# Triangular inverse of a delta-rule chunk: the merges to 64 and to 128 computed on 32x32 and 64x64 blocks

### What is the reference?

```python
def step(S, inp):
    qt, kt, vt, gt, bt = inp
    S = S * jnp.exp(gt)[..., None, None]
    v_adj = (vt - jnp.einsum('bhk,bhkv->bhv', kt, S)) * bt[..., None]
    S = S + kt[..., None] * v_adj[..., None, :]
    o = jnp.einsum('bhk,bhkv->bhv', qt, S)
    return (S, o)
```

### What was edited?

The merge to 32 (l = 0) stays as it was. In the merge to 64 (l = 1) each product is that of a 32x32 block, two for every chunk and head, and in the merge to 128 (l = 2) that of one 64x64 block. The blocks stand at partitions 0, 32, 64 or 96 and their products are written to the partitions where they belong. The results fill blocks that were zero, so they are copied into tf and tt, and the additions and the products with the identity go. In the merge to 64 VectorE copies the new block of tf and one of tt for both chunks together, and ScalarE the other block of tt; the other block of tf, which nothing reads later, is not made. The masks of l = 1 and l = 2 become one, so one of the mask stages of GpSimd in every group goes. The waits are arranged anew: the second merge starts when all results of the first are in, and its `lev_t` waits for both engines' Y.

For each group the merges to 64 and 128 have 40 matmuls of 128 columns and 3 of 512 before, and 40 of 32 columns and 16 of 64 columns after.

```diff
-PACK16 = (("ident16", (P,)), ("never16", (HG, P)), ("masks16", (4, P)), ("unit16", (2 * HG, BLK)),
+PACK16 = (("ident16", (P,)), ("never16", (HG, P)), ("masks16", (3, P)), ("unit16", (2 * HG, BLK)),
...
+    masks = masks[:2] + [masks[2] | masks[3]]
     c["masks16"] = np.stack([-m.astype(np.float16) for m in masks], axis=1)
...
-conv.1.5.2 jac.0.14 expand.0 conv.1.5.3 silu.1.2 pj.1.6.0 mask.0.3 split.16 pj.1.6.1 split.17 turn.0 plus_one.0
+conv.1.5.2 jac.0.14 expand.0 conv.1.5.3 silu.1.2 pj.1.6.0 split.16 pj.1.6.1 split.17 turn.0 plus_one.0
...
-        mneg = [sb(f"mneg{n}", [P, 2, HG, P], F16) for n in range(4)]
+        mneg = [sb(f"mneg{n}", [P, 2, HG, P], F16) for n in range(3)]
...
+        merged = {0: (), 1: [(slice(s, s + 32), slice(s + 32, s + 64)) for s in (0, 64)], 2: [(slice(0, 64), slice(64, P))]}
...
                 def lev_y(f, q, l):
+                    pe.wait_ge(g_mask, f * 4 + (2, 4, 4)[l])
+                    if l == 0:
+                        pe.wait_ge(d_tt, f + 1)
+                        pe.wait_ge(d_a, f * 2 + 2)
+                        pe.wait_ge(d_tb, f * 2 + 2)
+                    if l == 1:
+                        for s, n in ((d_T, 2 * f + 1), (a_T, f + 1), (d_TT, 3 * f + 1), (a_TT, 3 * f + 1)):
+                            pe.wait_ge(s, n)
+                    if l == 2:
+                        for s, n in ((d_T, 2 * f + 2), (d_TT, 3 * f + 2), (a_TT, 3 * f + 2)):
+                            pe.wait_ge(s, n)
                     for c in range(2):
-                        pe.wait_ge(g_mask, f * 6 + 2 * l + 2)
-                        if l == 0:
-                            pe.wait_ge(d_tt, f + 1)
-                            pe.wait_ge(d_a, f * 2 + 2)
-                        else:
-                            pe.wait_ge((d_T, a_T)[c], f * 2 + l)
-                            if c == 0:
-                                pe.wait_ge(d_TT, f * 3 + l)
+                        bk = (FA, FB)[c]
                         for h in range(HG):
-                            ins = pe.matmul((FA, FB)[c][:, h * P:(h + 1) * P], mneg[l + 1][:, c, h, :], tf[:, c, h, :],
-                                            start=True, stop=True)
+                            if l == 0:
+                                ins = pe.matmul(bk[:, h * P:(h + 1) * P], mneg[1][:, c, h, :], tf[:, c, h, :],
+                                                start=True, stop=True)
+                            for a, b in merged[l]:
+                                w = b.stop - b.start
+                                ins = pe.matmul(bk[b, h * w:(h + 1) * w], mneg[2][a, c, h, b], tf[a, c, h, a],
+                                                start=True, stop=True)
                         ins.then_inc(p_y, 1)
 
                 def lev_t(f, q, l):
-                    for c in range(2):
-                        pe.wait_ge((d_y, a_y)[c], f * 3 + l + 1)
-                        if l:
-                            pe.wait_ge((d_TT, a_TT)[c], f * 3 + l)
-                        else:
-                            pe.wait_ge(d_tb, f * 2 + 2)
-                        if c == 0 and l:
-                            pe.wait_ge(a_TT, f * 3 + l)
-                        if l < 2:
+                    if l == 0:
+                        for c in range(2):
+                            pe.wait_ge((d_y, a_y)[c], f * 3 + 1)
                             bk = (FC, FB)[c]
                             if c:
                                 pe.matmul(bk, ident16, tf[:, c].rearrange("p h t -> p (h t)"),
@@ -660,15 +666,40 @@
                                                 start=(c == 0), stop=True, skip_group_check=(c > 0))
                             ins.then_inc(p_T, 1)
                             if c == 1:
-                                pe.wait_ge(d_T, f * 2 + l + 1)
-                        bk = (FA, FC)[c]
-                        if c:
-                            pe.matmul(bk, ident16, tt[q][:, c].rearrange("p h t -> p (h t)"),
-                                      start=True, stop=True, skip_group_check=True)
-                        for h in range(HG):
-                            ins = pe.matmul(bk[:, h * P:(h + 1) * P], yl[:, c, h, :], tt[q][:, c, h, :],
-                                            start=(c == 0), stop=True, skip_group_check=(c > 0))
-                        ins.then_inc(p_TT, 1)
+                                pe.wait_ge(d_T, f * 2 + 1)
+                            bk = (FA, FC)[c]
+                            if c:
+                                pe.matmul(bk, ident16, tt[q][:, c].rearrange("p h t -> p (h t)"),
+                                          start=True, stop=True, skip_group_check=True)
+                            for h in range(HG):
+                                ins = pe.matmul(bk[:, h * P:(h + 1) * P], yl[:, c, h, :], tt[q][:, c, h, :],
+                                                start=(c == 0), stop=True, skip_group_check=(c > 0))
+                            ins.then_inc(p_TT, 1)
+                    if l == 1:
+                        pe.wait_ge(d_y, f * 3 + 2)
+                        pe.wait_ge(a_y, f * 3 + 2)
+                        a, b = merged[1][0]
+                        for c in range(2):
+                            for h in range(HG):
+                                n = c * HG + h
+                                ins = pe.matmul(FC[b, n * 32:(n + 1) * 32], tt[q][b, c, h, b], yl[b, c, h, 0:32],
+                                                start=True, stop=True)
+                        ins.then_inc(p_T, 1)
+                        for bk, (a, b) in ((FB, merged[1][1]), (FA, merged[1][0])):
+                            for c in range(2):
+                                for h in range(HG):
+                                    n = c * HG + h
+                                    ins = pe.matmul(bk[a, n * 32:(n + 1) * 32], yl[b, c, h, 0:32], tt[q][b, c, h, b],
+                                                    start=True, stop=True)
+                            ins.then_inc(p_TT, 1)
+                    if l == 2:
+                        a, b = merged[2][0]
+                        for c in range(2):
+                            pe.wait_ge((d_y, a_y)[c], f * 3 + 3)
+                            for h in range(HG):
+                                ins = pe.matmul((FA, FC)[c][a, h * 64:(h + 1) * 64], yl[b, c, h, 0:64], tt[q][b, c, h, b],
+                                                start=True, stop=True)
+                            ins.then_inc(p_TT, 1)
...
                 def lev_y(f, q, l):
                     act.wait_ge(p_y, f * 6 + 2 * l + 2)
-                    act.activation(flat(yl[:, 1]), FB, ACT.Copy).then_inc(a_y, 1)
+                    if l == 0:
+                        act.activation(flat(yl[:, 1]), FB, ACT.Copy).then_inc(a_y, 1)
+                    else:
+                        w = 32 * l
+                        rows = slice(0, P) if l == 1 else slice(64, P)
+                        act.activation(yl[rows, 1, :, 0:w], FB[rows, 0:HG * w].rearrange("p (h t) -> p h t", t=w),
+                                       ACT.Copy).then_inc(a_y, 1)
 
                 def lev_t(f, q, l):
-                    if l < 2:
-                        act.wait_ge(p_T, f * 4 + 2 * l + 2)
+                    if l == 0:
+                        act.wait_ge(p_T, f * 3 + 2)
                         act.activation(flat(tf[:, 1]), FB, ACT.Copy).then_inc(a_T, 1)
-                    act.wait_ge(p_TT, f * 6 + 2 * l + 2)
-                    act.activation(flat(tt[q][:, 1]), FC, ACT.Copy).then_inc(a_TT, 1)
+                        act.wait_ge(p_TT, f * 6 + 2)
+                        act.activation(flat(tt[q][:, 1]), FC, ACT.Copy).then_inc(a_TT, 1)
+                    if l == 1:
+                        a, b = merged[1][1]
+                        act.wait_ge(p_TT, f * 6 + 3)
+                        act.activation(tt[q][a, :, :, b], FB[a, 0:2 * HG * 32].rearrange("p (c h t) -> p c h t", c=2, t=32),
+                                       ACT.Copy).then_inc(a_TT, 1)
+                    if l == 2:
+                        a, b = merged[2][0]
+                        act.wait_ge(p_TT, f * 6 + 6)
+                        act.activation(tt[q][a, 1, :, b], FC[a, 0:HG * 64].rearrange("p (h t) -> p h t", t=64),
+                                       ACT.Copy).then_inc(a_TT, 1)
...
                 def lev_y(f, q, l):
                     dve.wait_ge(p_y, f * 6 + 2 * l + 1)
-                    dve.tensor_copy(yl[:, 0], heads(FA)).then_inc(d_y, 1)
+                    if l == 0:
+                        dve.tensor_copy(yl[:, 0], heads(FA)).then_inc(d_y, 1)
+                    else:
+                        w = 32 * l
+                        rows = slice(0, P) if l == 1 else slice(64, P)
+                        dve.tensor_copy(yl[rows, 0, :, 0:w],
+                                        FA[rows, 0:HG * w].rearrange("p (h t) -> p h t", t=w)).then_inc(d_y, 1)
 
```

(26 more changed lines are left out.)

### What does the profiler show before the change?

How to read it: one execution, slowest core, us unless ns; L and a number is a source line. 1 busy time by engine, 2 the same in 40 slices (tenths; PEclk the granted TensorE clock), 3 DMA queues, 4 the chain that set the end, 5 groups by cost and what they waited for, 6 DMA issues and landing times. The chain is left out here.

```text
span 415.2 us, 7986 instructions; the slowest of 8 cores (405.5 to 415.2 us)
## 1 busy us (share of the span) xinstructions
PE 377.0 (91%) x3027; PEld 309.0 (74%) x3027; DVE 237.4 (57%) x464; ACT 239.8 (58%) x500; POOL 257.8 (62%) x224
## 2 busy tenths in 40 slices
PE   3789889999999999999999987949999999898993
PEld 3788787998779977797568637748878887556782
DVE  1575657287744787645453266628555775455534
ACT  3786428953577445864345514577767866446660
POOL 0585859768794799944770831945959854332432
PEclk9999659999999999999999999969999999999998
DMA  7999140300008500390004508997797964000001
GB/s 158 330 299 245 35 124 2 103 2 2 2 0 232 164 2 2 104 276 3 2 2 125 172 8 193 292 303 220 224 267 189 232 111 151 2 0 2 0 2 51
DMA packets 11702, 48.08 MB, mean 116 GB/s; under 512 B 1296, under 2 KB 1808, under 8 KB 9872
## 3 DMA queue, kind: packets, MB, share of 16 engines
q1 hardware_dynamic: 11664, 47.57, 40.9%
HBM read 47.04 MB, written 0.52 MB: 115 GB/s over the span
## 5 line engine op out<-in xcount | busy, mean ns | idle before, releaser
L523 PE MATMUL bank<-xh,w_high 128*128 128x256 f32 x192 | 63.0, 328 | 4.3 <-POOL w_low L1079 1.7
L523 PE MATMUL bank<-xl,w_high 128*128 128x256 f32 x192 | 56.8, 296 | 0.0
L523 PE MATMUL bank<-xh,w_low 128*128 128x256 f32 x192 | 56.7, 295 | 0.0
L1079 POOL TENSOR_TENSOR w_low<-wp,w_high 128x512 fp32r<-128x512 f32 x32 | 40.4, 1280 | 18.8 <-ACT w_high L801 18.8
L1579 POOL TENSOR_TENSOR rot<-rot 128x1024 f32<-128x1024 f32 (+1 forms) x16 | 29.4, 1845 | 34.3 <-DVE rot L1494 34.3
L523 PEld LDWEIGHTS bank<-xh,w_high 128*128 128x128 f32 x192 | 38.9, 203 | 5.8 <-issue 4.0
L523 PEld LDWEIGHTS bank<-xl,w_high 128*128 128x128 f32 x192 | 39.4, 205 | 0.5 <-issue 0.5
L523 PEld LDWEIGHTS bank<-xh,w_low 128*128 128x128 f32 x192 | 39.3, 205 | 0.0
L736 PE MATMUL bank<-wo,at 128*128 128x512 f32 x64 | 33.5, 618 | 0.2 <-DVE at L1043 0.2
L1079 POOL TENSOR_TENSOR w_low<-wz,w_high 128x512 fp32r<-128x512 f32 x16 | 20.3, 1278 | 20.4 <-ACT w_high L801 20.3
L989 DVE CAST tc<-bank 128x128 f16<-128x128 f32 x56 | 16.2, 289 | 21.0 <-PE bank L617 20.2
(11 more groups left out here) (261 smaller groups left out, 1147.1 us busy)
## 6 DMA issues: line engine op xcount, KB each, us to landing
wp<-in_W_qkv SPq DMA_DIRECT2D x8, 512.0 KB, 13.1
wp<-in_W_qkv SPq DMA_DIRECT2D x4, 1024.0 KB, 14.1
wz<-in_W_z SPq DMA_DIRECT2D x4, 1024.0 KB, 9.9
wo<-in_W_out SPq DMA_DIRECT2D x4, 1024.0 KB, 10.1
wkq<-in_w_kc_q SPq DMA_DIRECT2D x4, 768.0 KB, 10.0
wkv<-in_WgT SPq DMA_DIRECT2D x6, 512.0 KB, 7.3
wp<-in_WqT SPq DMA_DIRECT2D x6, 512.0 KB, 7.9
wkv<-in_WuT SPq DMA_DIRECT2D x5, 512.0 KB, 11.3
```

The costliest lines, as they stand in the source:

```text
L523: ins = pe.matmul(bank, w[:, k, :], x[:, k, :], start=(k == 0 and part == 0), stop=(k == DC - 1 and part == 2))
L1079: pool.tensor_tensor(wl[n % RING], raw_tile(n), wh[n % RING].bitcast(F32), ALU.subtract).then_inc(g_wl, 1)
```

### What were the times without the change?

| what | value |
|---|---|
| time, median of 3 runs (lowest to highest) | 418.07 us (415.22 to 430.52) |
| the profiled execution: its time, and the span of its slowest core | 417.05 us, 415.2 us |
| TensorE matmul (PE) busy | 377.0 us (91%) |
| GpSimd (POOL) busy | 257.8 us (62%) |
| ScalarE (ACT), VectorE (DVE) busy | 239.8 us (58%), 237.4 us (57%) |
| from 107 to 121 us, with the merges of the second group: PE, POOL busy | 13.76 and 13.90 of 14.00 us |
| from 155 to 172 us, with the merges of the third group: PE, POOL busy | 16.61 and 17.00 of 17.00 us |
| granted TensorE clock in both stretches | 1.00 |

### What was expected?

The prediction took TensorE to bound the kernel around the merges. A likeliest saving of 1.1 us a group, 4.4 us over four groups, with nothing counted for masks or copies, gave 413.7 us, range 409.5 to 418.5 us.

### Faster or slower?

New time over old: 1.009, so slower.

The kernel after takes 421.08 us (median of 18 executions, 417.3 to 446.79). Its ratio to the kernel before is 1.009, with a 95% interval from 1.0057 to 1.0124: slower by 0.9%. The median of the kernel before in the same comparison, 430.87 us, holds executions that were disturbed on one die; the ratios, and the means over executions further down, leave such executions out on both sides. Against the 418.07 us of before, the ratio is a time of 421.8 us.

What follows compares the result with a forecast made beforehand.

Steps and rivals of the forecast that it cites:

- TensorE bounds the kernel there, and what shortens its queue shortens the whole.: Around two groups' merges TensorE reads busy 13.76 of 14.00 and 16.61 of 17.00 us, so a shorter queue saves time.
- Size of the saving: Merges to 64 and 128: 3.1 us of TensorE queue a group shrinks by 0.6 to 1.7 us, likeliest 1.1.
- the floor: Lowest assumed start spacing of the 56 small matmuls a group: 25 ns each, 1.4 us, taken from 16-column matmuls.
- the dear case: Highest spacing assumed within the saving for the 56 small matmuls a group: 45 ns each, 2.5 us.
- The shorter copies count for nothing, beyond keeping waits between merges as they are.: Copies between merges: shorter ones add no saving of their own and only keep the waits there unchanged.
- At full clock.: TensorE around the merges: read as busy at full clock in the profile before, with no term for a clock change.
- The way to the other side: Strongest counter-case, in the merges: matmuls at least 60 ns apart, joint waits 0.4 us a merge, 1.1 us more a group.
- The 9.3 us of masks on GpSimd count nothing.: GpSimd loses 8 of 24 masks, 9.3 us; counted as no saving, since a projection's low-parts wait is only 1.7 us.

### Why was the prediction wrong?

The forecast was 413.7 us, at most 418.5 us, and the kernel takes 421.08 us, 0.9% more than before. The main cause of the measured outcome: after the change the merges to 64 and to 128 wait, before their first product, for all copies of the merge before. In three of four groups of heads these joint waits took back on TensorE all that its smaller products saved, and together with these products they brought TensorE's clock down to half for some us after the merges. With the idle of these waits filled by products that nobody reads, and the merges taking as long as ever, the kernel took 415.9 us, 0.9964 of the kernel before in place of 1.009; the mean granted clock rose from 0.970 to 0.981 and the mean span of a core fell from 413.7 to 410.1 us. With the waits split nearly as finely as before the change, it took 413.58 us, a ratio of 0.9933.

- **"TensorE bounds the kernel there, and what shortens its queue shortens the whole."** Right as far as it goes: with the finer waits the merges of the third group take 4.38 in place of 5.56 us, and the way from the second group's iteration to the end of the layer 154.6 in place of 157.9 us (mean of eight cores). But TensorE is bound by its queue only while the queue has something to issue.
- **Size of the saving, 0.6 to 1.7 us a group, likeliest 1.1.** Right where no new wait stood in the way. The queue time of the small products fell by 1.6 us a group, from 3.1 to 1.54 us: they take 27.5 ns each on average, close to the floor of 25 ns. The work between them took 0.5 us longer, and so 1.1 us were left in the second group; with this counted in, a small product costs 36 ns, in the middle between the floor and the dear case of 45 ns. Sixteen products of 32 columns on two blocks of rows in turn start 12.5 ns apart. The TensorEngine Tiling page of the Trainium skill says, under Key Properties, that tiles work independently and can load and multiply in parallel; the 12.5 ns agree with that.
- **"The shorter copies count for nothing, beyond keeping waits between merges as they are."** This is the step that failed: the waits between merges were taken to stay as they were. The diff shows that they don't: the merge to 64 waited for two of VectorE's results, and only with its second half for one of ScalarE's, and now it waits for all four before its first product. In three of four groups nothing stands in front of the merges to cover this, and the gap before the merge to 64 went from 0.24 to 0.94 us, to the end of ScalarE's copy. Before the merge to 128 it went from 0.24 to 1.08 us: the products that used to overlap the copies are gone, and two copies of 0.4 us follow each other on VectorE before it starts. That is 1.54 us more of waiting a group, against 1.6 us saved; the merges of the third group took 5.63 us after and 5.56 us before. In the second group, with other work in both gaps, the same change gave 1.1 us (6.5 in place of 7.6 us).
- **"At full clock."** The stretch was at full clock before and was taken to remain so. After it, every core ran at half clock for 3 to 10 us in all between 80 and 225 us, and for 3 us more behind the first group's merges. The prediction had no term for this, and it is what turns a small gain into a loss: 3.6 us of mean core span. Within the kernel after, the way from the second group's iteration to the end of the layer takes 158.8 us on a core with 3 us at half clock and 161.3 us on one with 10 us. The page TensorE: Matmul & The Clock Gate of the Trainium skill states, under What's actually happening, that the clock is granted by how busy TensorE has been recently; the trace agrees as far as it goes: 3.45 of 5.14 us busy in the merges, and then 0.53 of full clock. But the kernel before with the joint waits alone idled longer, 2.0 us in a merge stage of 7.20 us where the kernel after idled 1.7 in 5.14 us, and kept 1.00. And with the small products and the finer waits the clock stayed at 1.00 from 80 to 225 us. So in that stretch the waits and the smaller products were both needed; behind the first group's merges three of eight cores fell with the finer waits too. Whether the products count by their size, or only by bringing the two waits closer together (both lie within 3.65 us after, and within 5.18 us with the joint waits alone), was not tried and stays open.
- **The way to the other side.** It named the joint waits at 0.4 us a merge, with small products no closer than 60 ns, and gave 422.5 us. That this comes near the measured time is luck. The waits were the right half of it, and twice as large (0.70 and 0.84 us in three groups); the blocks were cheap, and the clock was missing. It was left outside the range, though the diff shows the waits.
- **"The 9.3 us of masks on GpSimd count nothing."** Right: GpSimd's busy time fell from 257.8 to 249.2 us, and the weight loads of the merge to 32, which still need a mask just made, waited 1.4 us in all for it before and after.

With the joint waits alone put into it, the kernel before took 422.4 us, a ratio of 1.0123 (1.0092 to 1.0153). So without the small products the waits cost at least as much as the whole change does with them (1.0057 to 1.0124).

### What carries over to other kernels?

When a step on the bounding engine becomes shorter, list for each of its stages what it must wait for and what other work stands in the queue in front of it: a product that is computed for nothing also covers the copy next to it, and once it goes, the copy's length is the wait. Read waits as part of a diff with the same care as the arithmetic; moving four waits ahead of the first product cost here as much as the smaller products gave in three of four groups. And where the clock of the engine has fallen in some trace, as TensorE's did here behind two waits of about 1 us, price the stage behind the gap too, and look at the granted clock of every core before calling a stretch unchanged.

### What did the runs show of the hardware that was not expected?

- 32x32 block matmuls with two blocks of rows in turn start 12.5 ns apart (16 in 0.36 us with a mean of 172 ns), 64x64 ones 34 ns apart, 16-column ones over the whole array 25 ns and 128-column ones 55 ns. Over a whole group, with the starts of the stages, the small ones take 27.5 ns each.
- Full-array products next to a stage of small ones take longer: two of 512 columns in float32 take 1.06 us to the next start between two stages of small ones, and 0.91 us between two of full ones.
- The clock fell to half behind a stage with TensorE 3.45 of 5.14 us busy, in small products, on six of eight cores in the third group and four in the fourth, and did not fall with 5.18 of 7.20 us in full products, on any. Four identity products of 512 columns in each gap, which delay nothing, keep it at 1.00.
- A copy of 32 partitions x 256 float32 elements out of PSUM takes VectorE 0.42 us and ScalarE 0.38 us, and one of 128 partitions x 128 elements 0.29 and 0.28 us: half the data in a quarter of the partitions takes longer, and the 32-row results of the merge to 64 have the longer shape.
